# Turning the activated rows of an expert slot by DMA transposes instead of TensorE transposes

## What was changed

The activated rows are split where they lie, as rows, into two f16 tiles `hid_hl[0]` (ScalarE) and `hid_hl[1]` (VectorE). Each is then turned by a DMA transpose, issued from ScalarE's queue, into `hidt[0]` and `hidt[1]`. The first is issued once the `down` before has ended, which read the old `hidt`; the second once VectorE has written the low rows. `down` waits for both to land. The last slot is still turned by TensorE.

```diff
+        hid_hl = [at(f"hid_hl{p}", 184 + p, [P, HALF], F16) for p in range(2)]
...
+            def hid_high(s):
+
+                act.wait_ge(hid_ready, s + 1)
+                act.wait_ge(hidt_ld, 32 * (s + 1))
+                act.activation(hid_hl[0][:, :], hid[:, :], ACT.Copy).then_inc(hidt_hi, 1)
+                act.wait_ge(g2_done, s + 1)
+                act.wait_ge(hidt_hi, s + 1)
+                act.sem_inc(turn_go, 1)
+                act.dma_start_transpose(hidt[0][:, :, :], hid_hl[0][:, :]).then_inc(hidt_ld, 16)
+                act.wait_ge(hidt_done, s + 1)
+                act.sem_inc(turn_go, 1)
+                act.dma_start_transpose(hidt[1][:, :, :], hid_hl[1][:, :]).then_inc(hidt_ld, 16)
+
             def hidt_high(s):
-                act.wait_ge(hid_mm, s + 1)
+
+                act.wait_ge(hid_mm, 1)
+                act.wait_ge(g2_done, s + 1)
                 act.activation(hidt[0][:, :, :], ps[:, 6, :].rearrange("p (k n) -> p k n", k=KF), ACT.Copy).then_inc(hidt_hi, 1)
...
                 if not very_first:
-                    hidt_high(s - 1)
+                    hid_high(s - 1)
...
+            pe.sem_inc(hidt_ld, 32)
+            pe.sem_inc(g2_done, 1)
...
-            def down(s, slot, e):
+            def down(s, slot, e, last=False):
                 pe.wait_ge(ew_done, NC * e + NC + 4)
-                pe.wait_ge(hidt_done, s + 1)
+                if last:
+                    pe.wait_ge(hidt_done, s + 1)
+                else:
+                    pe.wait_ge(hidt_ld, 32 * (s + 2))
...
-                    turn_hid(s - 1)
                     turn_g(s + 1)
                     up(s, slot, e)
                     down(s - 1, 1 - slot, e - 1)
...
-                        turn_hid(s - 1)
                         turn_g(s + 1)
                         up(s, slot)
                         down(s - 1, slot, e)
...
             turn_hid(s_end - 1)
-            down(s_end - 1, 1, NE - 1)
+            down(s_end - 1, 1, NE - 1, last=True)
...
+            def hid_low(s):
+                dve.wait_ge(hidt_hi, s + 1)
+                dve.tensor_tensor(hid_hl[1][:, :], hid[:, :], hid_hl[0][:, :], ALU.subtract).then_inc(hidt_done, 1)
...
                 if not very_first:
-                    hidt_low(s - 1)
+                    hid_low(s - 1)
```

More of the change, by code:

```diff
@@ L257, in build @@
         g1_done = sem("g1_done"); ab_done = sem("ab_done"); silu_done = sem("silu_done"); hid_ready = sem("hid_ready")
-        hid_mm = sem("hid_mm"); hidt_hi = sem("hidt_hi"); hidt_done = sem("hidt_done"); g2_done = sem("g2_done"); y_ready = sem("y_ready"); sum_ready = sem("sum_ready"); sum_st = sem("sum_st")
+        hid_mm = sem("hid_mm"); hidt_hi = sem("hidt_hi"); hidt_done = sem("hidt_done"); hidt_ld = sem("hidt_ld"); turn_go = sem("turn_go"); g2_done = sem("g2_done"); y_ready = sem("y_ready"); sum_ready = sem("sum_ready"); sum_st = sem("sum_st")
         acc_ld = sem("acc_ld"); rowf_ready = sem("rowf_ready"); ohg_ready = sem("ohg_ready"); gate_mm = sem("gate_mm")
@@ L891, in slot_act @@
                     if not very_first:
-                        act.wait_ge(g2_done, s)
+                        act.wait_ge(g2_done, s + 1)
             act.wait_ge(lg_ready, NT)
@@ L1214, in turn_hid @@
                 pe.wait_ge(hid_ready, s + 1)
-                if not (isinstance(s, int) and s == 0):
-                    pe.wait_ge(hidt_done, s)
                 for k in range(KF):
@@ L1734, in y_out @@
             def y_out(s, slot):
-                dve.wait_ge(g2_done, s + 1)
+                dve.wait_ge(g2_done, s + 2)
                 if not (isinstance(s, int) and s == 0):
```

## The computation

```python
for e in experts:                       # D = 1024, F = 512
    a = xf @ W1a[e] + b1a[e]
    b = xf @ W1b[e] + b1b[e]
    y = (silu(a) * b) @ W2[e] + b2[e]   # the activated rows times W2
    out += w[e][:, None] * y
```

## Where the time went without the edit

| what | value |
|---|---|
| median of three runs | 1260.53 us (1255.82 to 1260.95) |
| the profiled execution, its own time | 1261.12 us |
| its span in the profile | 1259.6 us |
| TensorE busy | 1193.1 us (95%) |
| VectorE / ScalarE / GpSimd busy | 789.6 / 379.0 / 204.1 us |
| up matmuls, by line of the split product | 140.7 + 140.7 + 109.9 us |
| gathers of rows (`xg`) | 23, median 8.8 us from issue to landing |
| granted TensorE clock, 890 to 1220 us | 1.00 |

### Profiler output for the unedited kernel

The page is one execution under the profiler, slowest core; times in us unless marked ns, Lnnn a source line. Parts: engine busy times, 40 slices in busy tenths (PEclk is TensorE's granted clock), DMA queues, the critical chain, the costliest instruction groups (busy, mean ns, idle before and its releaser), DMA issues.

```text
span 1259.6 us, 19624 instructions
## 1 busy us (share of the span) xinstructions
PE 1193.1 (95%) x6503; PEld 627.0 (50%) x6504; DVE 789.6 (63%) x1351; ACT 379.0 (30%) x553; POOL 204.1 (16%) x180
## 2 busy tenths in 40 slices
PE   6999999999998999999999999678999999999994
PEld 3444565566654544444444555454444444444552
DVE  6874676637753599948786454546764756647532
ACT  5522232213222122313353222216242442414310
POOL 3400000001000243310000000011332222323310
PEclk9999999999998999999999999759999999999998
DMA  7311121212121234314344454239956748566221
GB/s 245 121 30 54 45 66 58 66 33 74 49 70 31 75 114 142 126 70 110 83 123 134 167 166 151 97 102 381 326 197 240 244 165 287 208 223 206 84 96 51
DMA packets 85451, 167.20 MB, mean 133 GB/s; under 512 B 31354, under 2 KB 32170, under 8 KB 85392
## 3 DMA queue, kind: packets, MB, share of 16 engines
q1 hardware_dynamic: 49648, 113.19, 26.9%
q0 software_dynamic: 13984, 48.00, 11.3%
q10 hardware_dynamic: 21760, 5.25, 2.2%
HBM read 128.76 MB, written 34.22 MB: 129 GB/s over the span
## 4 chain that ended last, share of the span: by engine, by line
PE 76%; DMA 8%; DVE 7%; issue 4%; ACT 2%; POOL 1%; ACTq 1%; DVEq 0%; POOLq 0%
PE ps L291 23%; PE ps L292 22%; PE ps L294 22%; DMA xg<-xf_scratch,slot_sb 5%; PE ps L1002 3%; DMA acc<-out,slot_sb 2%; PE ps L1167 1%; PE ps L1210 1%; DVE acc L1741 1%; POOL xg L634 1%; DVE y_sb L1738 1%; PE ps L1157 1%; PE ps L1055 1%; PE ps L1247 1%; DVE ew L346 1%
## 5 line engine op out<-in xcount | busy, mean ns | idle before, releaser
L291 PE MATMUL ps<-w,xt 128*128 128x512 f16 x480 | 183.3, 382 | 1.9 <-DVE q_s L1588 1.9
L292 PE MATMUL ps<-w,xt 128*128 128x512 f16 x480 | 182.9, 381 | 0.0
L294 PE MATMUL ps<-w,xt 128*128 128x512 f16 x480 | 182.9, 381 | 0.0
L291 PE MATMUL ps<-ew,xgt 128*128 128x512 f16 x368 | 140.7, 382 | 0.0
L292 PE MATMUL ps<-ew,xgt 128*128 128x512 f16 x368 | 140.7, 382 | 0.0
L294 PE MATMUL ps<-ew,xgt 128*128 128x512 f16 x368 | 109.9, 380 | 0.0
L634 POOL DMA_INDIRECT xg<-xf_scratch,slot_sb x23 | 56.4, 2453 | 312.0 <-issue 283.9
L886 ACT ACTIVATE ga<-ga 128x512 f32<-128x512 f32 x23 | 14.5, 630 | 218.8 <-DVE ga L1752 218.8
L294 PEld LDWEIGHTS ps<-w,xt 128*128 (+1 forms) x480 | 47.2, 98 | 57.5 <-issue 1.6
L291 PE MATMUL ps<-h,adj 128*128 128x512 f16 x200 | 75.3, 377 | 0.2
L292 PE MATMUL ps<-h,adj 128*128 128x512 f16 x200 | 75.5, 378 | 0.0
(11 more groups left out here) (272 smaller groups left out, 2263.5 us busy)
## 6 DMA issues: line engine op xcount, KB each, us to landing
est<-in_W1a SPq DMA_DIRECT2D x64, 256.0 KB, 6.5
est<-in_W1b SPq DMA_DIRECT2D x64, 256.0 KB, 7.7
est<-in_W SPq DMA_DIRECT2D x32, 512.0 KB
stage<-in_wqkv SPq DMA_DIRECT2D x48, 256.0 KB, 2.8
cnt<-cnt_scratch POOLq DMA_DIRECT2D x10, 640.0 KB, 5.3
cnt_scratch<-cnt_sb POOLq DMA_DIRECT2D x26, 240.0 KB, 2.7
x_in<-in_x SPq DMA_DIRECT2D x10, 512.0 KB, 4.4
x<-in_x SPq DMA_DIRECT2D x10, 512.0 KB, 3.3
```

Source lines behind the costliest of these rows:

```text
L291: pe.matmul(o, lhs[0], rhs[n][0], start=first, stop=False, skip_group_check=True)
L292: pe.matmul(o, lhs[0], rhs[n][1], start=False, stop=False, skip_group_check=True)
L294: mm = pe.matmul(o, lhs[1], rhs[n][0], start=False, stop=last, skip_group_check=True)
```

## On the chip

Run time went up by 11.4%.

The changed kernel took 1402.2 us (median of four runs, 1395.96 to 1406.21), the kernel before 1258.17 us in the same comparison: a ratio of 1.114, 95% interval 1.110 to 1.118. The change costs 144 us. The profiled execution took 1406.21 us, with a span of 1404.5 us.

The account below looks back on a forecast made before the run. TensorE was taken to bound the expert stage's 23 slots. To 1260.5 us, seven late first slots added 34 us, and turns saved and waits hidden took off 7, giving 1288 us, range 1264 to 1316.

Parts of the forecast that it names:

- the turns on TensorE cost 0.44 us each, at most 9.7 us: Expert stage: removing TensorE's transposes of activated rows in 22 slots saves at most 9.7 us, about 6 us after gathered-row waits.
- in the first step of an expert the low half comes too late: First slot of an expert: VectorE finishes low rows after weight conversions, just before down, so TensorE waits about 3.8 us.
- a landing of 4.5 us beside the weight loads: First slot of an expert: the low DMA transpose lands an estimated 4.5 us after issue while weights load.
- only seven slots would wait: Expert stage: seven first slots lose 4.8 us each, 34 us in all; the other 15 give back some 5 us.
- every slot inside an expert to have its low rows 4 us after the step begins: Slots inside an expert: low rows done some 4 us in, down due at about 11.5, so the transpose is hidden.
- landings over 7 us, when inner slots wait too: Upper end of the range, 1316 us: under weight loads transposes land in over 7 us and inner slots wait too.
- ScalarE held up behind VectorE, 1 us more per boundary, 7 us in all: First slot of an expert: ScalarE stands behind VectorE, delaying next-expert conversions and the next slot's turned rows, 1 us more.

## Looking back

### Why the prediction was wrong

The forecast was 1288 us, 27 us slower than before; measured were 1402 us, 144 us or 11.4% slower. The direction was right, the size was off by a factor of five.

**The main cause of the measured outcome.** VectorE writes the low rows of a slot behind its weight conversions, so the low DMA transpose is issued late, and at that moment the queues are full of weight and bias loads and of gathers. In 14 of 22 slots TensorE waits for it, 129.3 us in all, and while it idles its granted clock falls from 1.00 to 0.50, which costs about 32 us more in the down matmuls after the wait. With both halves written early, and the same transfers as in the changed kernel, the time was 1263.8 us and the wait 5.1 us. With the late order kept and seven eighths of the weight and bias loads of experts 2 to 7 left out it was 1316.0 us and 54.7 us. So either cure helps, and the loss comes from late issue and full queues together. How much of a slow landing is due to the gathers and reads of rows stays open, as no run left them out.

**Not contradicted, and not seen as time: the turns on TensorE cost 0.44 us each, at most 9.7 us.** With both halves written early and the waits for transposes nearly gone, the kernel was still 0.4% slower than before. In its trace, of an execution 13 us above the median, TensorE waited for gathered rows in ten places instead of six, 18.6 us instead of 4.0.

**Right: in the first step of an expert the low half comes too late.** In the step read most closely its rows were written at 1117.6, and TensorE stood ready for down at about 1118.5.

**The step that failed most: a landing of 4.5 us beside the weight loads.** It was estimated from 2.4 to 5.6 us measured for a DMA transpose in an earlier stage. Late landings had medians of 10.8 us in first steps and 14.4 us in second steps. A transpose of 128 x 512 f16 is 512 packets of 256 bytes. In the step read most closely the first one passed 3.8 us after the issue instead of 1.2, and the rest took 5.9 us, in part one for one with the packets of GpSimd's queue (166 against 167 in 2 us), where the high half had passed within 1 us. The waits thus were 9.2 us on average instead of 3.8. The kernel before had a hint: transfers of the same stage, the gathers, took a median of 8.8 us to land.

**The second step that failed: only seven slots would wait.** The forecast took every slot inside an expert to have its low rows 4 us after the step begins. That holds from an expert's third step on. In the second step three more conversions stand ahead of the low rows, the issue comes at 7.3 us, and with a median landing of 14.4 us that slot waits too: 14 waits, not 7. The trace of the kernel before showed it: in a second step VectorE started on its low rows 8.4 us after the step began (1099.77 and 1108.19). These second steps were named only as an upper end ("landings over 7 us, when inner slots wait too"), at 1316 us, which was too low as well.

**A term that was missing: the clock.** In the waits, of 9 us on average, the granted clock dropped from 1.00 to 0.50. The down matmuls then start 0.43 us apart instead of 0.215 us for the first of each 24, nine in the step read most closely. By the means, the changed trace has 147 more of these than the one before, 31.7 us. With 40 extra matmuls put into each of seven waits, 79 fewer ran slow and the kernel was 9 us faster than the changed one, although it did more work.

**Not seen: ScalarE held up behind VectorE, 1 us more per boundary, 7 us in all.** No wait of TensorE shows it. Its waits for other things than the transposes fell from 10.4 to 7.2 us, and both that are left lie in the first and the last slot.

The sum as it should have been, with the mean landings of 10.1 us in first and 13.0 us in second steps: the first matmul starts 0.1 us after a landing, and TensorE stands ready 0.7 and 4.2 us after the issue. That gives 7 x (10.1 + 0.1 - 0.7) + 7 x (13.0 + 0.1 - 4.2) = 67 + 62 = 129 us of waits. With 32 us for the clock, 10 us off for the turns and 3 us off for the other waits it comes to 148 us, and the span of the traced execution grew by 144.9 us.

### What to carry to other kernels

Price a DMA transpose by the traffic at the moment of its issue and not by its time in a quieter stage: it is 512 small packets here, and in the busy stretches each waited behind larger ones of other queues. Before turning an on-chip transpose into a DMA, look for the last instruction that writes its source and what stands ahead of it in that engine's program in every kind of iteration, the second as well as the first. And when a change makes TensorE wait for several microseconds, look up the granted clock behind it: here some ten matmuls after each wait of 9 us ran at half rate.

### What the runs showed of the hardware

- The 512 packets of 256 bytes of a DMA transpose passed within 1 us (1112 to 1113), beside 38 packets of SyncE's queue. Beside 708 packets of other queues (2.09 MB) they took about 6 us, after 3.8 us without any; in quiet steps the first one passed 1.2 us after the issue.
- Loads that read one row into 128 partitions held the DMA engines full at little data: 98.3% busy at 0.46 MB in 3 us (some light weight loads among them), against 100.7% at 1.21 MB in 3 us for the weight loads.
- The granted clock fell to 0.50 while TensorE idled from 1118.5 on (0.92 in the mean of 1120 to 1122, 0.50 from 1122), and was still there for the first 3.8 us of matmuls after the wait.
